# Sums of a graph network handed over by groups, a prologue in another order, and codes read ahead of weights

### What is the reference?

```python
x = layernorm(x + L0(x))   # messages of 64 by edge attributes, 4 heads, exp weights, segment_sum by dst
x = layernorm(x + L1(x))   # h_neigh = top-32 of x @ W_neigh; mean over edges by dst; + x @ W_self
x = layernorm(x + L2(x))   # proj[edge type, src] @ dst and proj_b[edge type, dst] @ src, means; + 2 x @ loop_weight
x = layernorm(x + L3(x))   # two attention layers: q.k over edges, exp, segment_sum by src, 8 heads of 16
```

### Which lines change?

1. `e0`, `e1`, `e2f`: PE raises `group_sum` once a group and DVE raises `group_added` once a group; `e2b` hands over sums by the group and adds by the half; the attentions keep one of each per tile. In `e1` and `e2f` the four products lie in two banks, two to a bank, and two such pairs of banks alternate; in `e2b` three pairs of banks rotate. `here_back` (bank 6) takes the place of `here_sum` there, and `self_pe` has bank 7 alone.
2. An add no longer waits on a semaphore for the one before it: outside the attentions each add has an explicit `dve.drain()` ahead of it. `e0_forward`, `e0_leaky`, `e0_max`, and the semaphores of `max` and `match_replace` are replaced by drains too.
3. DVE writes one-hots two groups ahead (`AHEAD`) in `e1`, `e2f`, `e2b`, and adds group n (not n-1) in body n, after the sum of the whole group.
4. The number of edges is summed in `e0` (a column of ones, 261 wide instead of 260); `e1` is 256 wide instead of 257.
5. Ahead of `e0`: the counts are unrolled, two at a time in flight; PE makes the tiles' first edges ahead of the blocks; DVE reduces the attributes' ranges while PE works and turns the blocks into tables after `gd_known`; the clearing of `acc` goes from POOL to DVE.
6. Ahead of `e2f`: the codes are read before the wait for `pf_done`, the clearing of `acc` stands before the wait for the table's stores.

The core of the diff:

```diff
+        by_tile = dict.fromkeys(["e3a", "e3b"], G)
+        SUMS = ADDS = dict.fromkeys(turn, 1) | {"e2b": 2} | by_tile
...
         def rows_summed(pool, s):
-            return lambda n, h: after(pool, "tile_sum", tiles0[s] + G * (n - R + 1) if n >= R else 0)
+            return lambda n, h: after(pool, "group_sum", summed(s, n - R) if n >= R else 0)
...
             def add(k):
                 b = of_tile[k]
-                if not whole or k == 0:
-                    after(dve, of(s, "tile_sum"), tiles0[s] + n * G + (G if whole else k + 1))
-                after(dve, of(s, "tile_added"), tiles0[s] + n * G + k)
-                nc.vector.tensor_tensor(acc[:, bass.ds(b * width, width)], acc[:, bass.ds(b * width, width)],
-                                        ps[:, bank + k, 0:width], ALU.add).then_inc(sem(of(s, "tile_added")), 1)
+                if k % sums == 0:
+                    after(dve, of(s, "group_sum"), sums0[s] + SUMS[s] * n + k // sums + 1)
+                if before is None:
+                    dve.drain()
+                else:
+                    before(k)
+                added = nc.vector.tensor_tensor(acc[:, bass.ds(b * width, width)], acc[:, bass.ds(b * width, width)],
+                                                sum_of(s, n, k, width), ALU.add)
+                if k % adds == adds - 1:
+                    added.then_inc(sem(of(s, "group_added")), 1)
...
             def body(n, h):
-                later = not isinstance(n, int) or n > 0
-                if later:
-                    add = adder(dve, s, block, n - 1, 0, width)
-                    add(0)
-                after(dve, "tile_sum", tiles0[s] + G * (n - R + 1))
-                one_hot(dve, s, slots, words, n, h)
-                if later:
-                    for k in range(1, G):
-                        add(k)
+                next_one_hot(dve, s, slots, words, n + AHEAD)
+                add_group(dve, s, block, n, width)
...
         def count_bin(dve, b):
-            nc.vector.tensor_scalar(mask, kbf, iota[:, bass.ds(b, 1)], 0.0, ALU.is_equal, ALU.add,
-                                    accum_out=cnt[:, bass.ds(b, 1)]).then_inc(sem("gd_count"), 1)
-            dve.wait_ge(sem("gd_count"), b + 1)
+            mask = scratch_gd[1 + b % 2]
+            after(dve, "gd_count", b - 1)
+            nc.vector.tensor_scalar(mask, kbf, iota[:, b:b + 1], 0.0, ALU.is_equal, ALU.add,
+                                    accum_out=cnt[:, b:b + 1]).then_inc(sem("gd_count"), 1)
...
-            pool.wait_ge(sem("gd_done"), 1)
-            pool.memset(acc[:, :], 0.0).then_inc(sem("acc_clear"), 1)
...
             link(nc.vector.memset(max0[:, :], LOWEST))
-            dve.wait_ge(sem("acc_clear"), 1)
+            link(nc.vector.memset(acc[:, :], 0.0))
```

More of the change, by code:

```diff
@@ L278, in tile_blocks, with summed, sum_of @@
             return numbers
-        def adder(dve, s, block, n, bank, width, whole=False):
+        def summed(s, n):
+            return sums0[s] + SUMS[s] * (n + 1)
+        def sum_of(s, n, k, width):
+            if s in ("e0", AGAIN):
+                return ps[:, G * (n % 2) + k, 0:width]
+            if s == "e2b":
+                return ps[:, (2 * n + k // 2) % 3 * 2 + k % 2, 0:width]
+            if s in ATTENTIONS:
+                return ps[:, 4 + k, 0:width]
+            at = k % 2 * 256
+            return ps[:, n % 2 * 2 + k // 2, at:at + width]
@@ L295, in add_tiles, with add_group, sum_group @@
+                if k % adds == adds - 1:
+                    added.then_inc(sem(of(s, "group_added")), 1)
+                return added
+            return add
+        def add_group(dve, s, block, n, width):
+            add = adder(dve, s, block, n, width)
             for k in range(G):
                 add(k)
[L298 to L302, removed]
+        def sum_group(pe, s, n, h, width, rhs):
+            sums, adds = G // SUMS[s], G // ADDS[s]
+            for k in range(G):
+                if k % adds == 0:
+                    if s == "e2b":
+                        after(pe, "group_added", adds0[s] + max(2 * n + k // 2 - 2, 0))
+                    elif s in ATTENTIONS:
+                        after(pe, "group_added", adds0[s] + max(n * G + k - G + 1, 0))
+                    else:
+                        after(pe, of(s, "group_added"), adds0[s] + max(n - 1, 0))
+                last = nc.tensor.matmul(sum_of(s, n, k, width), onehot[:, h, k, :], rhs(k), start=True, stop=True)
+                if k % sums == sums - 1:
+                    last.then_inc(sem(of(s, "group_sum")), 1)
@@ L313, in sum_dve, with next_one_hot @@
+        def next_one_hot(dve, s, slots, words, n):
+            if n < NG:
+                after(dve, "group_sum", summed(s, n - R) if n >= R else 0)
+                one_hot(dve, s, slots, words, n, n % R)
         def sum_dve(dve, s, slots, words, block, width, loop=groups):
+            for n in range(AHEAD):
+                next_one_hot(dve, s, slots, words, n)
             def body(n, h):
-                later = not isinstance(n, int) or n > 0
-                if later:
-                    add = adder(dve, s, block, n - 1, 0, width)
-                    add(0)
@@ L667, in gnn_program @@
         W0 = HEADS * F0 + HEADS
+        W0D = W0 + 1
         def e0_act(act, s):
@@ L1738, in _ @@
             link(nc.vector.tensor_tensor(falls[:, 0:1], falls[:, 0:1], falls[:, 1:2], ALU.add))
-            with dve.Fori(0, BINS) as b:
+            for b in range(BINS):
                 count_bin(dve, b)
+            dve.wait_ge(sem("gd_count"), BINS)
             dve.wait_ge(sem("gs_filled"), 16)
@@ L1938, in _ @@
                 dve.sem_inc(sem("pf_done"), 1)
-                link(nc.vector.memset(acc[:, :], 0.0))
                 dve.wait_ge(sem("codes_turned"), 1)
```

194 lines of the change are left out of this document (93 added, 101 removed).

### Where does the old version spend its time?

The page is one execution under the profiler, slowest core; times in us unless marked ns, Lnnn a source line. Parts: engine busy times, 40 slices in busy tenths (PEclk is TensorE's granted clock), DMA queues, the critical chain, the costliest instruction groups (busy, mean ns, idle before and its releaser), DMA issues.

```text
span 7307.4 us, 80105 instructions
## 1 busy us (share of the span) xinstructions
PE 4691.8 (64%) x17709; PEld 3338.2 (46%) x17709; DVE 4469.9 (61%) x11317; ACT 1213.7 (17%) x4097; POOL 5201.8 (71%) x5325
## 2 busy tenths in 40 slices
PE   4555565555555796777776655556666666666666
PEld 2333343233333343444444434335665655565655
DVE  6777667877775433555555444445666666666665
ACT  4565555000000100000000000002111112111113
POOL 4777775377777776777777777775777774777774
PEclk7777666777777898999999877777888887888887
DMA  3332222233333465555554333333333333333333
GB/s 98 57 58 54 51 51 42 78 106 106 105 101 98 103 159 141 158 158 158 157 158 118 105 105 105 105 105 85 104 104 103 103 104 84 104 104 104 104 103 78
DMA packets 499431, 753.21 MB, mean 103 GB/s; under 512 B 217890, under 2 KB 351256, under 8 KB 498712
## 3 DMA queue, kind: packets, MB, share of 16 engines
q0 software_dynamic: 236352, 604.00, 30.2%
q1 hardware_dynamic: 262616, 144.15, 7.3%
HBM read 622.95 MB, written 124.79 MB: 102 GB/s over the span
## 4 chain that ended last, share of the span: by engine, by line
PE 35%; issue 26%; POOL 15%; DMA 8%; DVE 7%; SPq 6%; ACT 2%; DVEq 1%; POOLq 0%; ACTq 0%
PE ps L301 24%; POOL rows L249 15%; PE ps L2069 5%; SPq L1502 5%; PE ps L996 4%; DMA rows<-table,slots_d 3%; DMA rows<-table3b,slots_s 2%; DMA rows<-table3a,slots_s 2%; DVE acc L289 2%; DVE msg L1442 1%; ACT msg L687 1%; ACT big L675 1%; SPq L1498 1%; DMA table2f<-big 1%; DVEq L289 0%
## 5 line engine op out<-in xcount | busy, mean ns | idle before, releaser
L289 DVE TENSOR_TENSOR acc<-acc,ps 128x257 f32 (+3 forms) x4992 | 1871.1, 375 | 1324.4 <-PE ps L301 1144.7
L301 PE MATMUL ps<-rows,onehot 128*128 128x257 f32 (+1 forms) x4992 | 1599.1, 476 | 1209.6 <-issue 1069.8
L249 POOL DMA_INDIRECT rows<-table,slots_d x1664 | 1672.7, 1005 | 639.7 <-issue 471.9
L301 PEld LDWEIGHTS ps<-rows,onehot 128*128 128x128 f32 x4992 | 1118.9, 235 | 1772.6 <-issue 1502.8
L301 PE MATMUL ps<-msg,onehot 128*128 128x136 f32 (+1 forms) x4992 | 1322.5, 428 | 543.0 <-ACT msg L687 437.3
L301 PEld LDWEIGHTS ps<-msg,onehot 128*128 128x128 f32 x4992 | 1011.9, 260 | 842.3 <-issue 601.9
L249 POOL DMA_INDIRECT rows<-table3a,slots_s x832 | 811.5, 975 | 269.8 <-issue 198.9
L249 POOL DMA_INDIRECT rows<-table3b,slots_s x832 | 808.3, 972 | 270.2 <-issue 196.5
L249 POOL DMA_INDIRECT rows<-table2b,slots_s x832 | 796.2, 957 | 269.8 <-issue 223.6
L249 POOL DMA_INDIRECT rows<-table2f,slots_d x832 | 788.2, 947 | 274.6 <-issue 201.1
L1421 DVE TENSOR_TENSOR big<-ps,rows 128x512 f32<-128x512 f32 x416 | 287.7, 692 | 742.0 <-DMA rows<-table3a,slots_s 361.6
(11 more groups left out here) (308 smaller groups left out, 4551.7 us busy)
## 6 DMA issues: line engine op xcount, KB each, us to landing
table2f<-big SPq DMA_DIRECT2D x80, 640.0 KB
table2b<-msg SPq DMA_DIRECT2D x200, 256.0 KB, 2.3
rows<-table,slots_d POOLq DMA_INDIRECT x1664
slots_d<-recs_d SPq DMA_DIRECT2D x832, 2.5 KB
rows<-table2f,slots_d POOLq DMA_INDIRECT x832
rows<-table2b,slots_s POOLq DMA_INDIRECT x832
rows<-table3a,slots_s POOLq DMA_INDIRECT x832
rows<-table3b,slots_s POOLq DMA_INDIRECT x832
```

The costliest lines, as they stand in the source:

```text
L249: nc.gpsimd.indirect_dma_start(out=rows[:, j, 0:width], out_offset=None, in_=table[:, :], in_offset=bass.IndirectOffsetOnAxis(ap=slots[:, ...
L289: nc.vector.tensor_tensor(acc[:, bass.ds(b * width, width)], acc[:, bass.ds(b * width, width)], ps[:, bank + k, 0:width], ALU.add).then_in ...
L301: nc.tensor.matmul(ps[:, bank + k, 0:width], onehot[:, h, k, :], rhs, start=True, stop=True).then_inc(sem(of(s, "tile_sum")), 1)
```

### How long did it take before?

| | |
|---|---|
| time, median of 3 runs (lowest to highest) | 7302.43 us (7297.39 to 7307.34) |
| the profiled execution's own time | 7309.14 us |
| its span, from first to last instruction | 7307.4 us |
| busy: POOL / PE / DVE / ACT | 71% / 64% / 61% / 17% of the span |
| mean granted TensorE clock | 0.81 of full speed |
| gathers | 4992, in six loops of 832 |

### What happened to the run time?

The kernel now needs 0.84% less time.

| | before | after |
|---|---|---|
| median of 6 runs each (lowest to highest), us | 7299.91 (7294.07 to 7307.34) | 7240.16 (7232.02 to 7245.67) |
| the profiled execution | 7309.14 | 7232.02 |
| its span | 7307.4 | 7230.2 |

The ratio is 0.9916, with a 95% interval from 0.9903 to 0.9929: 60 us less, where 30 were forecast. So a difference of a few microseconds between two of their windows isn't to be read as the change's: the unchanged `e3a` alone was 6.8 us shorter.

What follows compares the result with a forecast made beforehand. POOL's gathers (5.00 us a group of four) were taken to pace the six loops. Terms -16.5, -4.4, +2, +5.5 and -17.1 sum to -30.5: 7278.6 from 7309.1, or 7272 as median; own range 7245 to 7300, overall 7210 to 7345.

Steps and rivals of the forecast that it cites:

- the rival with the nearly free drain: Drains cost almost nothing, DVE stays near 4.2 us a group in `e0`, POOL remains the bound: about 7215; chance 0.17.
- signs of being wrong: Adds under 0.5 us apart, `e0` far from 1117, POOL idle in `e1`'s first half, `e2f` gathers of 1.1 us or more.
- Ahead of `e0`: Before the first loop: faster counts, reordered waits and no POOL memset start `e0` 16.5 us earlier, ends 12 and 18.
- a term mis-sized: Hand-over in `e0`: drains make DVE's group 5.37 us against 5.40 before, 4.4 us less, bounds -80 and +60.
- I take 0.21 ahead of adds ... and 0.15 ahead of others: In `e0`, the assumed price in us of an explicit drain, taken from the nearest rows; the largest unknown.
- POOL now has 0.37 us of slack per group the long ones fit into it: In `e0`, with DVE at 5.37 us a group and POOL at 5.00, lengthened gathers add no time.
- `e1`: In `e1`, DVE needs 19.75 us per four groups against POOL's 20.0 and barely fits: +2 us, ends -5 and +45.
- The codes ahead: At the start of `e2f`, reading codes ahead of the weights removes POOL's wait but for 0 to 1: -17.1 us.
- the read can now be done by about 2848 to 2852: Ahead of `e2f`, when the codes' read finishes, since the scatters end before the table does; POOL goes on 13.5 us later.
- `e2f` within: In `e2f`, the one-hot moves about 0.1 us against the gathers and costs nothing, by a small margin; ends 0 and 141.
- the rival priced at 62: In `e2f`, the one-hot meets a gather, a mean of 0.3 us a group, 62 us: 7334; chance 0.08.
- Tails: Ends of `e1`, `e2b` and `e2f`: adds follow the last tile by the group, +5.5 us together.

Runs made afterwards that it cites:

- e3a: Not a follow-up run: one of the kernel's two attention loops, unchanged by the change; 6.8 us shorter in the changed kernel's first profile.
- the two-drain run: Changed kernel with a second drain ahead of each add of `e0`: 7279.98 us, 40 more than the changed kernel.
- the two kernels at 1042 us: Kernel before with `e0`'s adds draining instead of waiting by semaphore, 7229.22 us; changed kernel without three repeated drains of `e0`, 7207.34 us.
- The run with doubled drains: Changed kernel with a second drain ahead of each add of `e1`: 7240.57 us, ratio to the kernel before 0.9915.
- A: The changed kernel, unedited: 7240.16 us at first, 7239.91 us when run again.
- B: The kernel before the change: median 7299.91 us; 7298.91 to 7303.04 us beside the experiments.
- the repeated ones: Changed kernel without `e0`'s three drains ahead of L770, L781 and the maximum, which repeat an add's drain: 7207.34 us.
- the semaphore variant of A: Changed kernel with each add of `e0` waiting by semaphore for the add before it instead of draining: 7233.86 us.

### Why was the prediction right, and where it was off?

Right were the sign, the earlier start, POOL as the pacer of `e1`, and DVE as the new limit of `e0`. The size was half: 30 us were forecast and 60 came, so that 7240 lies just outside the forecast's own range (7245 to 7300), between its 7272 and the 7215 of the rival with the nearly free drain. That rival's condition didn't come, DVE's group being 5.05 us and not 4.2. Of my signs of being wrong two came: a window of `e0` far from 1117, and gathers of over 1.1 us in `e2f`. (The chances that I gave to the forecast and its rivals add up to 1.03.)

- **Ahead of `e0`, right.** Forecast: POOL released at 64.4, DVE's first message 16.5 us earlier. Measured: 64.85, and 97.66 to 82.23, 15.4 earlier. The counts gave 13.1 us rather than 10.1 (I kept 0.04 of idle time, where neighbours now overlap by 0.08), PE's wait took 4.4 back. The first gather came at 75.64 rather than near 73: I had taken POOL's memset for a part of the 11.0 us between `gd_known` and the first gather, but the records set them. DVE's clearing started 1.44 us after the instruction ahead of it, for a reason that the profile doesn't name. Beside it gathers took 0.94 to 0.95 us, so the contention that I had priced at up to 5.5 us for one gather doesn't show for this memset.
- **`e0`, the mechanism right, a term mis-sized; this is the miss.** Forecast -4.4 us, measured -48.1 (-49.7 in the window, +1.6 behind it, as forecast). DVE did become the limit, as the two-drain run shows. But the step "I take 0.21 ahead of adds ... and 0.15 ahead of others" was too dear: it is 0.17 and 0.07, as the rows of `e0` after show. Four adds at 0.25 and two others at 0.15 are 1.3 us, not 1.62. A group takes 5.05 us, 5.40 with the maximum: 5.14 on average, not 5.37. (The drains alone would make it 5.05 on average; most of the 0.09 more is L751, which starts 0.01 us before the end of the add ahead of it and not 0.08.) 208 x 0.23 = 48 us. I had written that the term moves by 65 us for 0.05 of a drain; the nearest row was a wait on a semaphore, and a drain turned out 0.04 cheaper. The Trainium skill (VectorE: DVE Perf Modes, The DRAIN you can't avoid), by which it would add nothing, was no nearer: an add starts 0.17 us after its predecessor's end behind a drain and 0.08 us before it without one, so a drain adds 0.25 us.
- **And a step of reasoning failed in `e0`.** "POOL now has 0.37 us of slack per group the long ones fit into it" took the long gathers for given. They are an outcome of where DVE's operations fall. With DVE just below POOL's pace and drained adds, few are long (29 and 17 of 832 over 1.00 us in the two kernels at 1042 us); with DVE above it, they are as long as DVE's pace needs.
- **`e1`, right.** Forecast +2, measured -0.5. The run with doubled drains shows that the 91% load of A costs nothing in the sorting groups.
- **The codes ahead, half right.** Forecast -17.1. The wait of 17.1 us became 8.6, and POOL started `e2f` 4.1 us sooner behind its scatters: 12.6 together in the profiles. The step that failed is "the read can now be done by about 2848 to 2852": in B the last scatter left POOL at 2840.3, and with 7.7 us for the landing and 7.9 for the read it would have been done at about 2856.
- **`e2f` within, wrong by 5 to 12 us.** It was to cost "nothing, by a small margin": the one-hot's place drifts once it is two groups ahead, and the lengthening of all 832 gathers went from 1 to 6.6 us, and to between 6.3 and 13.1 in the other profiles with the same code in `e2f` and the usual clock. A small part of the rival priced at 62.
- **Tails.** +5.5 forecast, of it 2.1 behind `e1`, 2.1 behind `e2b` and 1.3 behind `e2f`. From the last gather of `e1` to its last add it is 2.0 us longer; the gaps behind `e2b` and `e2f` grew by 0.7 and 2.7.

By the profiles: -15.1 for the first gather, -48.1 in and behind `e0`, -0.5, -12.6 for the codes, +5.5 in `e2f`, +3.4 for the tails make -67; the other 10 of the 77 lie in the scatter stage, the attentions and the end, which differ as much between two profiles of one kernel.

### What carries over to other kernels?

If a loop is paced by POOL's gathers, look first at how long each gather is and which Vector operation with two SBUF inputs was running when it began; putting an operation that reads PSUM over the gather's start was worth 30 us in the two attentions, and taking three drains out of `e0`, so that DVE was off the limit, 31 there. A drain or wait on an engine with slack can save time by where it puts the work behind it (70 us in B), and costs in full from the point where that engine has no slack: count drains that repeat another. The place that was chosen held in the attentions, where DVE waits for the gathered rows in each group; it didn't in `e2f`, whose work drifts against the gathers.

### What did the runs show of the hardware?

- **When a gather is lengthened.** I had put the sensitive moment at 0.13 us into the gather. It is its start, or a few hundredths before it. Over all twelve profiles, some 2,970 gathers had a two-input operation of 0.3 us or more begin in their first 0.2 us with none running at their start, and none of them took over 1.00 us. Those that began inside such an operation, over 0.06 us behind its start and with over 0.2 us of it left, were all lengthened, some 4,070 of them, and ended 0.81 to 0.82 us after it, in nine of ten (the one-hot at 3109.03 above ends 0.58 us into the gather, which is 0.46 longer). Of those that began within 0.03 us of its start most were not. The operations themselves aren't longer for beginning inside a gather (L275 in `e2f` takes 0.68 us either way). The Trainium skill (GPSIMD Engine Reference, Key points) names two SBUF inputs as a case of contention; the trace agrees, and here only an operation already running counts.
- **A barrier.** Since such a gather ends a fixed time after the operation, an engine without slack can set POOL's pace with no semaphore between them, and POOL shows no idle time: 70.6 us of lengthening with two drains, 32.6 in A, 1.7 without the repeated ones.
- **Prices.** Behind a drain an add starts 0.17 us after the end ahead of it, behind a second one 0.21, behind a wait for its predecessor by semaphore 0.21, behind nothing 0.08 before it.
- **Landing.** SP, which waits for the scatters, issued the read behind them 7.7 us after the last one had left POOL in A, and 7.9 to 8.9 us after it in the seven other profiles with the read ahead and the usual clock.

What stays open: why B's order fell into its bad places (5.40 us a group) and the semaphore variant of A into better ones (1058 us) was not tried by itself, and of the parts of the change ahead of `e0` none was run alone.
